# Two-layer graph network on eight cores: the last group's layer-1 products in two sides, their sums copied ahead

## The diff under test

The last own unit is taken in two sides: columns 0 to 255 of the core's rows first, for f 0 and f 1, still in banks 0 and 1, then columns 256 to 511 in banks 4 and 5, opened anew. Behind the first side the whole banks 0 and 1 are copied: their left halves are then complete, their right halves hold the sums of the seven earlier groups. The second side's sums are added to the copies by VectorE, one bank at a time. The result products of blocks 0 and 1 (left half) come between the second side's f 0 and f 1, those of blocks 2 and 3 behind them. The helper `finish_result` reads the last group's x as before, and the banks of the results are others.

```diff
@@ -31,7 +31,8 @@
 WARM_BANK = 3
 BANK_T = 6
 PROJ_BANKS = (7, 3)
-RESULT_BANKS = (4, 5, 2, 6)
+RESULT_BANKS = (2, 6, 7, 3)
+SIDE_BANKS = (4, 5)
 
 
 
...
@@ -134,7 +135,6 @@
         for kind in {step[0] for step in steps}:
             nth.update(count(steps, kind))
     unit_of = {step: 2 * i for i, step in enumerate(step for step in pe_steps if step[0] in UNITS)}
-    units = 2 * len(unit_of)
 
     adds = [step for step in dve_steps if step[0] == "add"]
     sums_of = [[step for step in dve_steps if step[0] == "sum" and step[1] == r] for r in range(GROUPS)]
...
@@ -292,6 +294,8 @@
 
         def slot(k):
             return tiles[k] if k < SLOTS else more_tiles[k - SLOTS]
+
+        final_x = xs[:, END_OF[OWN] % X_RING]
 
         def early_x(g):
             return xs[:, g % X_RING]
...
@@ -608,17 +612,38 @@
                     wait_multiplied(dve, g)
                     nc.vector.tensor_tensor(low_half, tile, hi[:, high_of(g, half)[0]].bitcast(F32), ALU.subtract
                                             ).then_inc(lov_ok, 1)
-            dve.wait_ge(unit_ps, units)
+
+            def add_side(f):
+                dve.wait_ge(last_own, 3 + f)
+                nc.vector.tensor_tensor(turned[:, f, DF:GN], turned[:, f, DF:GN], ps[:, SIDE_BANKS[f], 0:DF], ALU.add
+                                        ).then_inc(own_ok_dve, 1)
+
+            def scale_result(b):
+                dve.wait_ge(res_ps, b + 1)
+                nc.vector.scalar_tensor_tensor(out=hY[:, 1, b], in0=ps[:, RESULT_BANKS[b], 0:DF],
+                                               scalar=d1[:, OWN, b:b + 1], in1=bl1s[:, :],
+                                               op0=ALU.mult, op1=ALU.add).then_inc(scaled_ok, 1)
+
+            def finish_result(b):
+                dve.wait_ge(scaled_ok, b + 1)
+                nc.vector.scalar_tensor_tensor(out=hY[:, 1, b], in0=hY[:, 1, b], scalar=0.0, in1=final_x[:, b],
+                                               op0=ALU.max, op1=ALU.add).then_inc(res_ok, 1)
+
             dve.wait_ge(proj_ps, 2 * GROUPS)
-            nc.vector.tensor_copy(turned[:, 1], ps[:, 1, :]).then_inc(own_ok_dve, 1)
-            for b in range(QB):
-                dve.wait_ge(res_ps, b + 1)
-                then(nc.vector.scalar_tensor_tensor(out=hY[:, 1, b], in0=ps[:, RESULT_BANKS[b], 0:DF],
-                                                    scalar=d1[:, OWN, b:b + 1], in1=bl1s[:, :],
-                                                    op0=ALU.mult, op1=ALU.add))
-                nc.vector.scalar_tensor_tensor(out=hY[:, 1, b], in0=hY[:, 1, b], scalar=0.0,
-                                               in1=xs[:, END_OF[OWN] % X_RING, b],
-                                               op0=ALU.max, op1=ALU.add).then_inc(res_ok, 1)
+            dve.wait_ge(last_own, 2)
+            nc.vector.tensor_copy(turned[:, 1, :], ps[:, 1, :]).then_inc(own_ok_dve, 1)
+            dve.wait_ge(own_ok, 1)
+            dve.wait_ge(own_ok_dve, 1)
+            add_side(0)
+            scale_result(0)
+            finish_result(0)
+            scale_result(1)
+            finish_result(1)
+            add_side(1)
+            scale_result(2)
+            finish_result(2)
+            scale_result(3)
+            finish_result(3)
 
         @block.scalar
         def _(act):
...
@@ -711,9 +736,9 @@
                     if i >= Y_RING:
                         act.wait_ge(unit_ps, unit_of["own", END_ORDER[i - Y_RING]] + 2)
                     nc.scalar.activation(Yparts[:, i % Y_RING, 0], hY[:, i % 2], ACT.Copy).then_inc(Yhi_ok, 1)
-            act.wait_ge(unit_ps, units)
             act.wait_ge(proj_ps, 2 * GROUPS)
-            nc.scalar.activation(turned[:, 0], ps[:, 0, :], ACT.Copy).then_inc(own_ok, 1)
+            act.wait_ge(last_own, 1)
+            nc.scalar.activation(turned[:, 0, :], ps[:, 0, :], ACT.Copy).then_inc(own_ok, 1)
 
         @block.tensor
         def _(pe):
...
@@ -736,6 +761,10 @@
                                                 operand(j), start=opens and b == 0 and j == 0,
                                                 stop=closes and j == QB - 1, skip_group_check=True)
                 last.then_inc(unit_ps, 1)
+
+            def result(b, f):
+                return nc.tensor.matmul(ps[:, RESULT_BANKS[b], 0:DF], turned[:, f, b * P:(b + 1) * P], Wl1s[:, f],
+                                        start=f == 0, stop=f == KF - 1)
 
             col_steps = [step for step in pe_steps if step[0] in ("erow", "col", "late")]
 
...
@@ -855,7 +884,39 @@
                             last = nc.tensor.matmul(ps[:, PROJ_BANKS[half], b * DF:(b + 1) * DF],
                                                     turned[:, i % 2, at:at + P], W2s[:, :], start=True, stop=True)
                         last.then_inc(proj_ps, 1)
-                if kind == "own":
+                if kind == "own" and g == OWN:
+                    i = END_OF[g]
+                    pe.wait_ge(Ylo_ok, i + 1)
+                    pe.wait_ge(late_read, 2 * GROUPS)
+                    for half in range(2):
+                        wait_low(pe, g, half)
+                    for side in range(2):
+                        for f in range(KF):
+                            into = ps[:, SIDE_BANKS[f], 0:DF] if side else ps[:, f, 0:DF]
+                            at = slice(side * DF, (side + 1) * DF)
+                            if (side, f) == (1, 1):
+                                pe.wait_ge(own_ok, 1)
+                                pe.wait_ge(own_ok_dve, 1)
+                                pe.wait_ge(x1_ok, 2 * GROUPS)
+                                for b in range(2):
+                                    result(b, 0)
+                                    result(b, 1).then_inc(res_ps, 1)
+                            for nb in range(QB):
+                                high = hi[:, high_of(g, nb // 2)[0], nb % 2, at]
+                                low_half = half_tile(last_stay(OWN, g)[0], nb // 2)[1][:, nb % 2, at]
+                                Yhi = Yparts[:, i % Y_RING, 0, nb, f * P:(f + 1) * P]
+                                Ylo = Yparts[:, i % Y_RING, 1, nb, f * P:(f + 1) * P]
+                                nc.tensor.matmul(into, Yhi, high, start=side == 1 and nb == 0, stop=False)
+                                nc.tensor.matmul(into, Ylo, high, start=False, stop=False)
+                                last = nc.tensor.matmul(into, Yhi, low_half, start=False, stop=nb == QB - 1)
+                            last.then_inc(last_own, 1)
+                    pe.wait_ge(own_ok_dve, 2)
+                    for b in (2, 3):
+                        result(b, 0)
+                    pe.wait_ge(own_ok_dve, 3)
+                    for b in (2, 3):
+                        result(b, 1).then_inc(res_ps, 1)
+                if kind == "own" and g != OWN:
                     i = END_OF[g]
                     pe.wait_ge(Ylo_ok, i + 1)
                     for half in range(2):
...
@@ -864,23 +925,14 @@
                         low_half = half_tile(last_stay(OWN, g)[0], half)[1]
                         for j in range(2):
                             nb = 2 * half + j
-                            first, final = i == nb == 0, i == GROUPS - 1 and nb == QB - 1
+                            first = i == nb == 0
                             for f in range(KF):
                                 Yhi = Yparts[:, i % Y_RING, 0, nb, f * P:(f + 1) * P]
                                 Ylo = Yparts[:, i % Y_RING, 1, nb, f * P:(f + 1) * P]
                                 nc.tensor.matmul(ps[:, f, :], Yhi, high[:, j], start=first, stop=False)
                                 nc.tensor.matmul(ps[:, f, :], Ylo, high[:, j], start=False, stop=False)
-                                last = nc.tensor.matmul(ps[:, f, :], Yhi, low_half[:, j], start=False, stop=final)
+                                last = nc.tensor.matmul(ps[:, f, :], Yhi, low_half[:, j], start=False, stop=False)
                         last.then_inc(unit_ps, 1)
-            pe.wait_ge(own_ok, 1)
-            pe.wait_ge(own_ok_dve, 1)
-            pe.wait_ge(x1_ok, 2 * GROUPS)
-            pe.wait_ge(late_read, 2 * GROUPS)
-            for b in range(QB):
-                for f in range(KF):
-                    last = nc.tensor.matmul(ps[:, RESULT_BANKS[b], 0:DF], turned[:, f, b * P:(b + 1) * P],
-                                            Wl1s[:, f], start=f == 0, stop=f == KF - 1)
-                last.then_inc(res_ps, 1)
 
     return nc
 
```

More of the change, by code:

```diff
@@ L253, in build_program @@
         Yhi_ok = sem("Yhi_ok")
+        last_own = sem("last_own")
         own_ok = sem("own_ok")
@@ L272, in build_program @@
         own_ok_dve = sem("own_ok_dve")
+        scaled_ok = sem("scaled_ok")
         res_ok = sem("res_ok")
```

## The computation

```python
def layer0(h, adj, W1, b1, W2, b2):
    h = (h @ W1.T + b1) @ W2.T + b2
    A = adj + eye
    r = rowsum(A) ** -0.5
    return (r[:, None] * A * r[None, :]) @ h

def layer1(h, adj, W, b):
    d = rowsum(adj) ** -0.5
    return relu(((d[:, None] * adj * d[None, :]) @ h) @ W + b)

# x: 4096 x 256, adj: 4096 x 4096, float32
x = x + layer0(relu(layernorm(x)), adj, ...)
x = x + layer1(relu(layernorm(x)), adj, ...)
```

## The kernel as it stood

| | us |
|---|---|
| time, median of 2 (lowest to highest) | 387.3 (386.71 to 387.89) |
| the profiled execution's own time | 386.8 |
| its span on the slowest core (core 2) | 385.3 |
| spans of the eight cores | 381.5 to 385.3 |
| TensorE busy on core 2 | 342.6 (89%) |
| VectorE busy | 205.5 (53%) |
| ScalarE busy | 107.1 (28%) |

### One profiled run, no edit

The page is one execution under the profiler, slowest core; times in us unless marked ns, Lnnn a source line. Parts: engine busy times, 40 slices in busy tenths (PEclk is TensorE's granted clock), DMA queues, the critical chain, the costliest instruction groups (busy, mean ns, idle before and its releaser), DMA issues.

```text
span 385.3 us, 7383 instructions; the slowest of 8 cores (381.5 to 385.3 us)
## 1 busy us (share of the span) xinstructions
PE 342.6 (89%) x2610; PEld 327.1 (85%) x2610; DVE 205.5 (53%) x385; ACT 107.1 (28%) x232; POOL 91.0 (24%) x98
## 2 busy tenths in 40 slices
PE   0286667999988999999999999999899999999994
PEld 0175557999978999999999999999799998988883
DVE  0357733983853476357473532202454687878624
ACT  0475564223320000000000000005004486785820
POOL 1011013005002200301203021000925564866410
PEclk9997587999996999999999999999999999999999
DMA  6999999999999899989999974535677051140001
GB/s 209 328 344 332 347 334 347 336 345 316 331 348 334 250 301 309 339 296 327 324 324 345 351 250 121 163 111 171 212 199 240 1 219 54 58 164 2 0 0 58
DMA packets 14869, 90.93 MB, mean 236 GB/s; under 512 B 1776, under 2 KB 2800, under 8 KB 4976
## 3 DMA queue, kind: packets, MB, share of 16 engines
q1 hardware_dynamic: 14832, 90.45, 70.7%
HBM read 89.92 MB, written 0.52 MB: 235 GB/s over the span
## 4 chain that ended last, share of the span: by engine, by line
PE 75%; DMA 14%; DVE 4%; ACT 3%; issue 2%; SPq 1%; DVEq 0%; ACTq 0%
PE ps L735 55%; DMA tiles<-adj 9%; PE ps L873 4%; PE ps L871 4%; PE ps L872 4%; PE ps L855 4%; DMA xs<-x 2%; DMA more_tiles<-adj 2%; PE ps L812 1%; PE ps L726 1%; ACT xs L646 1%; PE ps L772 1%; DVE rsum L498 1%; DVE xsum L486 1%; PE ps L842 1%
## 5 line engine op out<-in xcount | busy, mean ns | idle before, releaser
L735 PE MATMUL ps<-U,tiles 128*128 128x129 f32 (+1 forms) x1696 | 197.9, 277 | 4.5 <-DVE U L553 2.0
L735 PEld LDWEIGHTS ps<-U,tiles 128*128 128x128 f32 x1696 | 194.3, 193 | 5.9 <-issue 5.6
L679 ACT ACTIVATE hi<-tiles 128x1024 fp32r<-128x1024 f32 x16 | 16.6, 1051 | 156.5 <-PE ps L735 146.5
L569 DVE TENSOR_TENSOR acc<-acc,ps 128x258 f32<-128x258 f32 x56 | 23.2, 422 | 62.6 <-PE ps L735 62.4
L418 POOL TENSOR_TENSOR power<-degree,half_neg 128x4 f32<-128x4 f32 x8 | 8.1, 1010 | 150.2 <-DVE degree L519 150.2
L735 PE MATMUL ps<-U,more_tiles 128*128 128x129 f32 (+1 forms) x352 | 41.2, 275 | 0.1
L735 PEld LDWEIGHTS ps<-U,more_tiles 128*128 128x128 f32 x352 | 40.2, 191 | 0.4 <-issue 0.3
L726 PE MATMUL ps<-ident,hY 128*128 128x128 f32 x64 | 12.0, 349 | 24.8 <-ACT hY L641 21.0
L726 PEld LDWEIGHTS ps<-ident,hY 128*128 128x128 f32 x64 | 9.8, 183 | 25.9 <-issue 25.9
L772 PE MATMUL ps<-W1s,turned 128*128 128x128 f32 x128 | 24.7, 372 | 5.4 <-ACT turned L654 5.4
L772 PEld LDWEIGHTS ps<-W1s,turned 128*128 128x128 f32 x128 | 23.0, 278 | 7.3 <-issue 7.3
(11 more groups left out here) (70 smaller groups left out, 335.8 us busy)
## 6 DMA issues: line engine op xcount, KB each, us to landing
tiles<-adj SPq DMA_DIRECT2D x64, 1024.0 KB, 10.2
more_tiles<-adj SPq DMA_DIRECT2D x13, 1024.0 KB, 11.4
xs<-x SPq DMA_DIRECT2D x16, 512.0 KB, 8.0
out<-hY SPq DMA_DIRECT2D x4, 128.0 KB, 1.7
Wl1s<-Wl SPq DMA_DIRECT2D x1, 256.0 KB, 7.0
W1s<-W1t SPq DMA_DIRECT2D x1, 128.0 KB, 3.6
W2s<-W2t SPq DMA_DIRECT2D x1, 128.0 KB, 6.5
b2s<-b SPq DMA_DIRECT2D x1, 128.0 KB, 7.1
```

Source lines behind the costliest of these rows:

```text
L569: nc.vector.tensor_tensor(acc[:, at, 0:COL_ONE], acc[:, at, 0:COL_ONE], ps[:, 4 + half, 0:2 * UW].rearrange("p (b n) -> p b n", b=2)[:, :, ...
L679: nc.scalar.activation(hi[:, place], half_tile(stay[0], half)[0], ACT.Copy).then_inc(hi_ok, 1)
L735: last = nc.tensor.matmul(ps[:, bank, b * UW + cols.start:b * UW + cols.stop], tile[:, j, at:at + P], operand(j), start=opens and b == 0 a ...
```

## A guess before measuring

The prediction took TensorE to bound the end, with a 1.22 us wait for the copy. It summed -1.2 (wait) + 0.1 (products) + 0.1 (pause, queue) = -1.0 us, from 387.3 to 386.3 us, range 385.2 to 387.7 us.

## Timing with the edit

Run time stayed within half a per cent, down by 0.3%.

| | before | changed |
|---|---|---|
| time, median | 387.12 us (39 runs) | 385.87 us (40 runs) |
| ratio to before (95% interval) | | 0.997 (0.9959 to 0.998) |
| span of the profiled execution, slowest core | 385.3 us (core 2) | 385.7 us (core 5) |
| its own time | 386.8 us | 387.2 us |
| own 7's first product to VectorE's last end, slowest core | 12.20 us | 11.05 us |

Three of the 39 executions and two of the 40 (399 to 410 us) were in a slower state that comes to any kernel, and the ratio is of the others. The change gains 0.3%, between 0.8 and 1.6 us of 387. The profiled execution of the changed kernel is not a short one: its core 5 comes to own 7 1.55 us later than core 2 of before (372.56 against 371.01 us). Ahead of own 7 the two kernels do the same work, and the cores of one execution differ by 5 us (380.6 to 385.7 us), so the two spans don't show the change.

What follows compares the result with a forecast made beforehand.

Steps and rivals of the forecast that it cites:

- wait for the copy: Between the last own product and the first result product: TensorE's wait for VectorE's copy goes, -1.2 us.
- 48 short products for 24 long ones: Last own unit: 48 products of 256 columns replace 24 of 512, +0.1 us in the sum.
- pause, queue: Term of the sum at the kernel's end, +0.1 us; TensorE was to hardly pause at the last addition.
- VectorE behind the last result: Kernel's end: VectorE through some 1.5 us behind the last product, about the 1.7 us of before.
- The copy fits under the products: Second side, last own unit: VectorE's copy needs about 1.2 us and hides under 12 products, some 1.35 us.
- Short products at 0.111 us each, 5.3 to 5.6 us: Last own unit: 48 products, spaced like a similar fp32 product's records, cost 0 to 0.2 us more.
- A load of 0.19 us could bound the short products (390.0 us): Last own unit, slower case: 48 products take 9.1 us, 3.7 more; chance under one in ten.
- The last addition is covered by two result products: Behind the second side: four result records of blocks 2 and 3 cover the addition, 0.93 against some 0.95 us.
- VectorE's tail behind the last result product about the same, 1.5 against 1.7 us: Kernel's end: two pairs of VectorE operations, 0.48 + 0.43 us each, start 0.36 us before the last product ends.

## Looking back

### Why the prediction was right

The time came out near where the prediction put it: 386.3 us forecast and 385.87 us measured, a gain of 1.0 us forecast and 1.16 us measured by the ratio (0.8 to 1.6). The main cause is the one it named: before, TensorE waited 1.22 us between the last own product and the first result product for VectorE's copy of the sums; with the copy taken under the second side's products that wait is gone. With the same two sides, but the copies behind the last product, the 1.22 us came back and the stretch from the last group's first product to VectorE's last end took 12.52 us, against 12.20 before and 11.05 changed. Term by term, from the traces:

| term | forecast | measured |
|---|---|---|
| wait for the copy | -1.2 us | -1.22 us |
| 48 short products for 24 long ones | +0.1 us | +0.16 us |
| result products, pause of TensorE | +0.1 us ("pause, queue") | -0.04 us |
| VectorE behind the last result | nothing (1.5 against 1.7 us, taken for the same) | -0.05 us (1.69 to 1.64 us) |
| sum | -1.0 us | -1.15 us |

- *The copy fits under the products.* Right. VectorE's copy needs 1.21 us with its start and the restart of TensorE (0.16 + 0.69 + 0.36), and the 12 products it runs under take 1.44 us. In the changed kernel it ended 0.48 us ahead of the first result product.
- *Short products at 0.111 us each, 5.3 to 5.6 us.* Mis-sized. They start 0.120 us apart, so 48 take 5.76 us; 24 long ones, 0.227 us apart, took 5.44 us, and 5.60 us to the end of the last. The 5.40 us that the prediction set against them was the length of the stretch it had read (371.20 to 376.60), not of the 24 products (371.01 to 376.61). With the results following at once, that last 0.16 us is no longer waited out, which leaves +0.16 us; with the copies behind the short products it is +0.32 us (12.52 against 12.20 us). The Trainium skill, "TensorE: Matmul & The Clock Gate", section "Back-to-back issue gap", gives an isolated gap of columns/2.4 + 2.5 ns, 109 ns for 256 columns and 216 for 512. The traces have 120 and 227, some 11 ns above it at either width, at granted clock 1.00. An estimate by that section's formula would have put the price of the shorter products at 24 x 2.5 ns = 0.06 us.
- *A load of 0.19 us could bound the short products (390.0 us).* It doesn't: the loads overlap, and the products keep 0.12 us.
- *The last addition is covered by two result products.* Right to 0.05 us: eight result records take 1.94 us there and 1.89 us where no addition is waited for.
- *VectorE's tail behind the last result product about the same, 1.5 against 1.7 us.* Near in size (1.64 against 1.69 us), wrong in reading; this is the step that failed. The prediction took 1.7 us behind the last result for what the work needs. A pause of VectorE of 0.46 us stood in it, of which 0.35 us was on the path: with fourteen idle waits put into VectorE's list earlier, the kernel before lost the pause on all cores and its stretch fell from 12.20 to 11.85 us. The changed kernel has the pause too, one block earlier, where VectorE would have waited for TensorE anyway; the same waits take the pause away and leave the stretch at 11.05 us. And the results of the last two blocks, 0.46 us apart while a pair of operations takes 0.93 us, do cost something: 1.63 us behind the last result against 1.34 us where the pause is out of both. So a cost of 0.29 us was covered by 0.35 us of a pause that moved. The 1.5 us itself was too short: the prediction took 0.48 + 0.43 us for a pair of operations, but some 0.11 us stand between the two, and two pairs took 1.96 us (381.65 to 383.61) and not 1.82.

Of the 1.15 us, then, 0.80 us is the change of order (the copy hidden, less the products and the pairing of the last results), and 0.35 us came from where VectorE's pause happened to fall. That part was luck: without it the change is worth 0.2 us less than forecast, not 0.15 us more. Results between the products carry none of it: with all of them behind the second side the stretch took 11.02 us, and 10.71 us with the pause moved.

### What to carry to other kernels

Where the last product of a long sum is followed by copy, second product and epilogue, split the columns, copy the finished part under the rest, and add what is missing behind it: here this took away a wait of 1.22 us for 0.16 us that the 24 added products cost. Space the last results as far apart as the epilogue takes for one, rather than in pairs; here the pairs cost 0.29 us at the end of the trace, which the times of whole runs could not tell. Ahead of sizing a tail, look in it for idle time with no wait behind it; a few instructions more or less elsewhere on that engine can move it, and change the time by 0.1% (0.35 us here) for no reason that lies in the change.

### What the runs showed of the hardware

VectorE paused once in the tail, for 0.46 us and on all eight cores, and the pause goes by the place in its instruction stream and not by the work: four more waits moved it by one block of four places, and with fourteen it was gone from the tail of all three kernels that had them. The traces also time the transfers of an instruction queue ("q14 instruction" on the page), and one transfer of 8 KB goes with the pause: it starts 0.6 to 1.0 us behind the pause's end on the eight cores of the kernel before, of the changed one, of the one with four waits and of the two others that pause. With the fourteen waits it starts 0.64 to 0.70 us behind VectorE's last operation ahead of its idle time, 11.2 to 12.4 us ahead of VectorE's last end; on the slowest core of the kernel before with these waits it stands at 371.28 us, and the kernel before without them has no such transfer between 370 and 372 us on its own. So fourteen waits moved the pause's place into idle time. As the transfer starts only behind the pause, VectorE did not stand still for these bytes. The Trainium skill, "Runtime: NRT & Kernel Launch", section "Instruction fetch mechanics", says that engines take their instructions in blocks of 256 and that crossing a block is mostly hidden. A place that is fixed in the stream, and a transfer of instructions that moves with it, fit such a crossing; what VectorE does in the 0.46 us was not shown, as no run here changed how instructions are fetched or looked at a second crossing. By that page's word it would cost little; the rows have 0.46 us between two operations, and 0.35 us at the end of the kernel.
